# Two moves in a graph-network kernel: tanh ahead of the next strip's copies, features behind the last row sums

## The chip, the cores and the metric

The kernel runs on one core of one Trainium2 chip. The metric is the device time of one execution in microseconds. All data are float32.

## The reference

```python
def reference(x, adj, ...):            # x 8192x64, adj 8192x8192
    h = relu(layernorm(x))
    # layer 0: MLP and diffusion over the graph
    u = tanh(concat([h, t]) @ W1 + b1) @ W2 + b2
    hb = h @ B.T
    x = x + u + adj @ hb - adj.sum(1, keepdims=True) * hb
    # layer 1: attention with 8 heads of 8, masked by -1e10 * (1 - adj)
    h = relu(layernorm(x))
    feats = h @ W
    scores = leaky_relu(a_self[:, None] + a_neigh[None, :]) - 1e10 * (1 - adj)
    x = x + relu(softmax(scores) @ feats + bias)
    return x
```

The mask leaves of each softmax only the neighbour with the largest entry of adj in that row, when its lead is large enough. The kernel therefore looks for the largest entry of each row and gathers one row of feats; a slow general path, not taken with these inputs, stands behind a flag.

## The kernel before

adj is given transposed in 128 chunks of 2 MB. A strip is 512 rows of the output, 16 strips in all, each with 8 chunks, which SyncE loads into a ring of four slots. PE reads each chunk twice: `products` (L715, 8 matmuls of 512 columns) multiplies it with the normalised x into the PSUM bank `acc`, and `sums` (L723, 8 more) multiplies it with a block of ones into `row_sums`. DVE folds the chunk into running maxima. In the profile a float32 matmul appears as two instructions, so the sums of two chunks are x32 in the timeline, and the products of four chunks x64.

What belongs to a strip after its last chunk is done inside the next strip. For strip s PE's program (`strip`, L780 to L808) is, in this order: wait for rows_copied of strip s - 1; sums of chunks 0 and 1; turn_maxima and turn_sums of strip s - 1 (turn_sums, L738, waits for rows_copied, acc_copied and hid_done); products of 0 and 1; products and sums of 2 and 3; sums of 4 and 5; turn_h1(s - 1); products of 4 and 5; products of 6 and 7 (gives acc_full); features(s - 1), which waits for h1_t; sums of 6 and 7; mlp_hidden(s), which fills ps_hid for tanh. PE works in program order.

ScalarE's program for a strip is `finish_strip` (L410 to L431): copy acc to acc_sb once acc_full is there (gives acc_copied), copy row_sums to row_sb once all sums are done (gives rows_copied), tanh(s) into hidden (gives hid_done), then copy the turned sums, prepare h_strip for the next strip's mlp_hidden, take the square root of the variance, relu of the turned h1 into h1_t, copy feats from PSUM once `features` is done, and store them with a DMA issued from ScalarE (L431). Tanh and the square root need different tables, so each strip has two loads of tables (1.28 us each). ScalarE also works in program order: `finish_strip` runs 15 times in a loop and a last time behind it.

DVE does the residual and the layer norm of strip s - 1 between its chunks 3 and 5 (`residual`, L555, `scale_h1`, L579), searches the largest class and, from rows that POOL gathers, the largest candidate. Behind the last strip a chain of residual, search and gathers ends the kernel.

The orders are written out by hand; no planner takes part.

Of the kernel before, what the change touches and what calls it, by code (L numbers as in the profile page):

```python
# [51 lines left out]
def build(nc, x, adj, adj_t, w1, w1_t, b1, t_in, w2, b2, b_t, w_gat, w_gat_t, att_self, att_neigh, bias, out):  # L52
    with ExitStack() as ctx:
# [176 lines left out]
        def slot(n):  # L230
            return ring[:, (n % RING) * CB * W:(n % RING + 1) * CB * W]
# [133 lines left out]
        @block.scalar  # L365
        def _(act):
            act.wait_ge(pool_const, 12)

            def square(g):
                act.wait_ge(pro_centred, g + 1)  # L370
                if g >= 2:
                    act.wait_ge(pro_var, g - 1)
                act.activation(squares[g % 2][:, :], x_pb[:, g * CB:(g + 1) * CB, :].rearrange("p b d -> p (b d)"),
                               ACT.Square).then_inc(pro_squared, 1)

            def deviation(g):
                act.wait_ge(pro_var, g + 1)
                act.activation(pstat[:, 3, g * CB:(g + 1) * CB], pstat[:, 2, g * CB:(g + 1) * CB], ACT.Sqrt,
                               bias=eps[:, :], scale=1.0 / D).then_inc(pro_std, 1)

            def place(g):

                act.wait_ge(pro_turned, g + 1)
                for half, src in enumerate(pro_banks):
                    act.copy(h_by_block[:, g * (CB // TB) + half], src).then_inc(pro_h, 1)

            for g in range(NC + 2):
                if g < NC:
                    square(g)
                if g >= 2:  # L390
                    place(g - 2)
                if g < NC:
                    deviation(g)
            act.wait_ge(w_ext_ready, 1)
            for k in range(2):
                half = slice(k * D, (k + 1) * D)
                act.copy(w_ext[half, k * FA + D:(k + 1) * FA], ps_feat[half, 0, 0:2 * HEADS]).then_inc(w_ext_done, 1)

            def tanh(s):
                act.wait_ge(hid_ready, s + 1)  # L400
                act.activation(hidden[:, :], ps_hid[:, :], ACT.Tanh, bias=hid_bias[:, 3:4])\  # L401
                    .then_inc(hid_done, 1)

            def strip_h(s):

                for k in range(2):
                    act.copy(h_strip[k * D:(k + 1) * D, :].rearrange("d (m q) -> d m q", q=P),  # L407
                             h_by_k[:, 2 * k:2 * k + 2, bass.ds(s * P, P)]).then_inc(strip_h_done, 1)

            def finish_strip(s, last=False):  # L410

                act.wait_ge(acc_full, s + 1)
                act.copy(acc_sb[:, :], acc[0][:, :]).then_inc(acc_copied, 1)
                act.wait_ge(pe_chunk, s * NC + NC)
                act.copy(row_sb[:, :], row_sums[:, :]).then_inc(rows_copied, 1)
                tanh(s)
                act.wait_ge(acc_turned, s + 1)
                act.copy(acc_tq[:, :, :], ps_acc[:, :, 0:D + 1]).then_inc(acc_tq_done, 1)  # L418
                if not last:
                    strip_h(s + 1)  # L420
                act.wait_ge(var_done, s + 1)
                act.activation(stat[:, 3, :], stat[:, 2, :], ACT.Sqrt, bias=eps[:, :], scale=1.0 / D)\  # L422
                    .then_inc(std_done, 1)
                act.wait_ge(h1_turned, s + 1)
                act.activation(h1_t[:, :], (ps_hid if last else ps_turn)[:, 0:W // 2], ACT.Relu).then_inc(h1_t_done, 1)  # L425
                act.wait_ge(feat_ready, s + 1)
                act.copy(feats[:, bass.ds(s * (TB * FA), TB * FA)],  # L427
                         ps_feat[:, :, :].rearrange("q t f -> q (t f)")).then_inc(feat_done, 1)
                act.wait_ge(feat_done, s + 1)
                dst = feats_by_q[:, bass.ds(s, 1), :].rearrange("q a (k d) -> q (a k) d", d=D)  # L430
                act.dma_start(dst, feats_v[:, bass.ds(s * TB, TB), 0:D]).then_inc(feat_stored, 16)  # L431

            act.wait_ge(pro_h, 2 * NC)
            strip_h(0)
            act.wait_ge(dve_const, 4)
            with act.Fori(0, S - 1) as s:
                finish_strip(s)
            finish_strip(S - 1, last=True)

            act.wait_ge(flag_done, 1)  # L440
            general = act.value_load(flag[0:1, 0:1], min_val=0, max_val=1)
            with act.If(general != 0):
                with act.Fori(0, NB * HEADS) as n:
                    act.wait_ge(gen_max, n + 1)
                    act.activation(h_t[:, :], h_t[:, :], ACT.Exp, bias=gap[:, 1, 0:1], accum_out=gap[:, 2, 0:1])\
                        .then_inc(gen_exp, 1)
# [255 lines left out]
        def _(pe):  # L702
# [9 lines left out]
            def arrived(s, c):  # L712
                pe.wait_ge(chunk_in[c % RING], s * (16 * NC // RING) + 16 * (c // RING + 1))

            def products(c):  # L715

                for b in range(CB):
                    at = (b % 2) * D
                    last = pe.matmul(acc[0][at:at + D, :], x_pb[:, c * CB + b, :], slot(c)[:, b * W:(b + 1) * W],  # L719
                                     start=(c == 0 and b < 2), stop=(c == NC - 1 and b >= CB - 2))  # L720
                return last

            def sums(c):  # L723

                for b in range(CB):
                    at = (b % 4) * QUAD
                    last = pe.matmul(row_sums[at:at + QUAD, :], ones_cols[:, :], slot(c)[:, b * W:(b + 1) * W],  # L727
                                     start=(c == 0 and b < 4), stop=(c == NC - 1 and b >= CB - 4))
                return last

            def mlp_hidden(s):
                pe.wait_ge(strip_h_done, 2 * s + 2)
                for k in range(2):
                    last = pe.matmul(ps_hid[:, k * (W // 2):(k + 1) * (W // 2)], w1_sb[:, k * HID:(k + 1) * HID],  # L734
                                     h_strip[:, :], start=True, stop=True)
                last.then_inc(hid_ready, 1)
# [22 lines left out]
            def turn_maxima(s):  # L759
                pe.wait_ge(runmax_done, s + 1)  # L760
                for k in range(TB):
                    last = pe.transpose(ps_turn[:, k * P:(k + 1) * P], runmax[:, k * P:(k + 1) * P], ident[:, :])  # L762
                last.then_inc(runmax_turned, 1)
# [9 lines left out]
            def features(s):  # L773
                pe.wait_ge(h1_t_done, s + 1)
                for m in range(2):
                    last = pe.matmul(ps_feat[:, 2 * m:2 * m + 2, :].rearrange("q t f -> q (t f)"),  # L776
                                     h1_t[:, m * P:(m + 1) * P], w_ext[:, :], start=True, stop=True)
                last.then_inc(feat_ready, 1)

            def strip(s):  # L780

                pe.wait_ge(rows_copied, s)
                for c in (0, 1):
                    arrived(s, c)
                    sums(c)
                turn_maxima(s - 1)
                turn_sums(s - 1)
                for c in (0, 1):
                    products(c).then_inc(pe_chunk, 1)
                for c in (2, 3):  # L790
                    arrived(s, c)
                    products(c)
                for c in (2, 3):
                    sums(c).then_inc(pe_chunk, 1)
                for c in (4, 5):
                    arrived(s, c)
                    sums(c)
                turn_h1(s - 1, ps_turn)
                for c in (4, 5):
                    products(c).then_inc(pe_chunk, 1)  # L800
                for c in (6, 7):
                    arrived(s, c)
                    last = products(c)
                last.then_inc(acc_full, 1)
                features(s - 1)
                for c in (6, 7):
                    sums(c).then_inc(pe_chunk, 1)
                mlp_hidden(s)  # L808

            pe.wait_ge(pool_const, 3)  # L810
# [22 lines left out]
            with pe.Fori(1, S) as s:  # L833
                strip(s)
# [79 lines left out]
```

## Time and profile before

| | us |
|---|---|
| median of 2 runs | 891.61 (890.93 to 892.29) |
| profiled execution | 890.93 |
| its span in the profile | 889.1 |
| busy PE | 765.8 (86%) |
| busy DVE | 728.0 (82%) |
| busy ScalarE | 130.0 (15%) |
| busy POOL | 173.9 (20%) |
| mean DMA rate | 317 GB/s |

Span and busy times are of the one profiled execution; 1.8 us of its time lie around the span. An engine's idle time costs something only where another engine waits for it.

### The profile page before, as it was taken

The numbers are of one execution on the slowest core, as the hardware profiler recorded it, in microseconds if no ns is written. First come the engines' busy times: TensorE is split into PE (matmuls) and PEld (weight loads), VectorE is DVE, ScalarE is ACT, GpSimd is POOL, SyncE is SP. The second block draws the span as 40 slices with busy tenths as digits, with TensorE's granted clock in tenths as the row PEclk, the third lists the DMA queues.
The fourth block names the chain that finished last, engine by engine and source line by source line (L and its number), as shares of the span: only waits on it lengthen the run. The fifth ranks groups of instructions, "written<-read, shape, count | busy, mean of one in ns | idle before, by whom it ended". The sixth has DMA issues, their size and how long they took to land.

```text
span 889.1 us, 13351 instructions
## 1 busy us (share of the span) xinstructions
PE 765.8 (86%) x5222; PEld 275.1 (31%) x5222; DVE 728.0 (82%) x958; ACT 130.0 (15%) x212; POOL 173.9 (20%) x160
## 2 busy tenths in 40 slices
PE   3898999999999999999999999999999999940000
PEld 1323343333333333434343434333333333320000
DVE  5889889999898989898989898989989898943111
ACT  2424011111102020202020202011111102020000
POOL 1000303030201102030303030303020110217775
PEclk9999999999999999999999999999999999975555
DMA  9796898989898989898989989898989898501221
GB/s 372 280 429 255 342 389 327 393 330 389 336 387 364 382 342 386 332 391 335 386 337 383 371 348 392 328 392 328 392 328 392 359 384 352 221 17 40 52 58 43
DMA packets 37261, 281.48 MB, mean 317 GB/s; under 512 B 14336, under 2 KB 18560, under 8 KB 20736
## 3 DMA queue, kind: packets, MB, share of 16 engines
q1 hardware_dynamic: 24704, 275.02, 76.8%
q0 software_dynamic: 4096, 4.20, 2.0%
q10 hardware_dynamic: 8448, 2.10, 1.0%
q8 instruction: 7, 0.11, 0.1%
q14 instruction: 6, 0.05, 0.0%
HBM read 277.10 MB, written 4.19 MB: 316 GB/s over the span
## 4 chain that ended last, share of the span: by engine, by line
PE 83%; POOL 7%; SPq 4%; issue 3%; DMA 1%; DVE 1%; ACT 1%; POOLq 0%; ACTq 0%; DVEq 0%
PE acc L719 48%; PE row_sums L727 25%; POOL gathered L359 7%; SPq L256 4%; PE ps_hid L734 2%; PE ps_feat L776 1%; PE ps_xb L755 1%; PE ps_acc L748 1%; PE ps_turn L762 1%; DMA ring<-in_adj_t 1%; PE ps_acc L753 1%; PE ps_acc L751 1%; PE ps_turn L769 1%; POOL cand L350 0%; DMA gathered<-feats_dram,best 0%
## 5 line engine op out<-in xcount | busy, mean ns | idle before, releaser
L719 PE MATMUL acc<-ring,x_pb 128*64 128x512 f32 x2048 | 448.3, 594 | 0.0
L727 PE MATMUL row_sums<-ring,ones_cols 128*32 128x512 f32 x2048 | 234.3, 602 | 18.6 <-DMA ring<-in_adj_t 18.6
L505 DVE TENSOR_TENSOR max_lo<-max_lo,ring 128x2048 f32<-128x2048 f32 x96 | 219.7, 2288 | 37.5 <-DMA ring<-in_adj_t 36.7
L719 PEld LDWEIGHTS acc<-ring,x_pb 128*64 128x64 f32 x2048 | 143.8, 137 | 282.7 <-issue 280.9
L506 DVE TENSOR_TENSOR max_hi<-max_hi,ring 128x2048 f32<-128x2048 f32 x96 | 219.7, 2288 | 0.0
L350 POOL DMA_INDIRECT cand<-in_adj,cls_row x64 | 77.1, 1205 | 650.5 <-DVE cls_row L535 635.8
L727 PEld LDWEIGHTS row_sums<-ring,ones_cols 128*32 128x32 f32 x2048 | 61.6, 111 | 164.0 <-issue 159.2
L359 POOL DMA_INDIRECT gathered<-feats_dram,best x64 | 63.3, 989 | 19.5 <-issue 19.5
L643 DVE TENSOR_TENSOR gathered<-gathered,bias_row 128x512 f32<-128x512 f32 x8 | 5.6, 695 | 68.1 <-DMA gathered<-feats_dram,best 68.1
L427 ACT COPY feats<-ps_feat 128x320 f32 (+1 forms) x16 | 6.8, 426 | 216.4 <-PE ps_feat L776 216.4
L512 DVE TENSOR_TENSOR max_lo<-max_lo,max_hi 128x2048 f32<-128x2048 f32 x16 | 36.7, 2293 | 2.0
L500 DVE TENSOR_TENSOR max_lo<-ring 128x2048 f32<-128x2048 f32 x16 | 36.7, 2292 | 2.0
L341 POOL TENSOR_TENSOR x_tq<-x_tq,b_row 128x256 f32 x16 | 31.0, 1937 | 37.0 <-DMA bias_row<-in_bias 36.8
L502 DVE TENSOR_TENSOR max_hi<-ring 128x2048 f32<-128x2048 f32 x16 | 36.5, 2284 | 0.0
L422 ACT ACTIVATE stat<-stat,eps 128x4 f32<-128x4 f32 x16 | 4.8, 298 | 176.2 <-DVE stat L577 176.2
L734 PE MATMUL ps_hid<-h_strip,w_sb 128*128 128x256 f32 x64 | 19.0, 421 | 3.0 <-ACT h_strip L407 3.0
L425 ACT ACTIVATE h_t<-ps_turn 128x256 f32<-128x256 f32 x15 | 5.8, 384 | 104.4 <-PE ps_turn L769 104.4
L401 ACT ACT_TABLE_LOAD x16 | 20.5, 1283 | 0.3
L422 ACT ACT_TABLE_LOAD x16 | 20.5, 1283 | 0.3
L514 DVE TENSOR_TENSOR max_lo<-max_lo 128x1024 f32<-128x1024 f32 x16 | 19.6, 1225 | 0.5
L530 DVE FIND_INDEX8 idx_cls<-top_cls,ps_turn 128x8 uint32<-128x128 f32 x64 | 17.4, 290 | 0.3 <-issue 0.3
L418 ACT COPY acc_tq<-ps_acc 128x260 f32<-128x260 f32 x16 | 6.0, 376 | 75.5 <-PE ps_xb L755 75.5
(95 smaller groups left out, 415.6 us busy)
## 6 DMA issues: line engine op xcount, KB each, us to landing
ring<-in_adj_t SPq DMA_DIRECT2D x128, 2048.0 KB, 9.3
x_tq<-in_x SPq DMA_DIRECT2D x1, 2048.0 KB, 31.0
feats_dram<-feats ACTq DMA_DIRECT2D x16, 128.0 KB, 2.6
out<-gathered SPq DMA_DIRECT2D x8, 256.0 KB, 2.2
x_pb<-in_x SPq DMA_DIRECT2D x1, 1536.0 KB, 7.8
cand<-in_adj,cls_row POOLq DMA_INDIRECT x64
gathered<-feats_dram,best POOLq DMA_INDIRECT x64, 2.4
x_pb<-in_x SPq DMA_DIRECT2D x1, 512.0 KB, 4.6
```

The lines of the kernel that those rows point to most:

```text
L256: sp.dma_start(dst, src).then_inc(consts_in, 16)
L341: pool.tensor_tensor(x1, x1, b2_row[:, :].unsqueeze(1).to_broadcast([P, TB, D]), ALU.add).then_inc(x_b2_done, 1)
L350: pool.indirect_dma_start(out=cand[:, k, :], out_offset=None, in_=classes, in_offset=bass.IndirectOffsetOnAxis(ap=cls_row[:, k:k + 1], axi ...
L359: pool.indirect_dma_start(out=gathered[:, t, :], out_offset=None, in_=feats_dram, in_offset=bass.IndirectOffsetOnAxis(ap=best[:, t:t + 1], ...
L500: dve.tensor_tensor(max_lo[:, :], lo, hi, ALU.max).then_inc(hi_done, 1)
L502: dve.tensor_tensor(max_hi[:, :], lo, hi, ALU.max).then_inc(hi_done, 1)
L505: dve.tensor_tensor(max_lo[:, :], max_lo[:, :], lo, ALU.max).then_inc(lo_done, 1)
L506: dve.tensor_tensor(max_hi[:, :], max_hi[:, :], hi, ALU.max).then_inc(hi_done, 1)
L512: dve.tensor_tensor(max_lo[:, :], max_lo[:, :], max_hi[:, :], ALU.max).then_inc(fold, 1)
L719: last = pe.matmul(acc[0][at:at + D, :], x_pb[:, c * CB + b, :], slot(c)[:, b * W:(b + 1) * W], start=(c == 0 and b < 2), stop=(c == NC - ...
L727: last = pe.matmul(row_sums[at:at + QUAD, :], ones_cols[:, :], slot(c)[:, b * W:(b + 1) * W], start=(c == 0 and b < 4), stop=(c == NC - 1 ...
L734: last = pe.matmul(ps_hid[:, k * (W // 2):(k + 1) * (W // 2)], w1_sb[:, k * HID:(k + 1) * HID], h_strip[:, :], start=True, stop=True)
```

## The change

tanh leaves `finish_strip`. tanh(0) stands ahead of the loop, and tanh(s + 1) behind `finish_strip(s)`, at the end of the loop's body. On PE, features(s - 1) stands behind the row sums of chunks 6 and 7, directly ahead of mlp_hidden(s). Nothing else changes.

```diff
@@ def finish_strip(s, last=False):
                 act.copy(acc_sb[:, :], acc[0][:, :]).then_inc(acc_copied, 1)
                 act.wait_ge(pe_chunk, s * NC + NC)
                 act.copy(row_sb[:, :], row_sums[:, :]).then_inc(rows_copied, 1)
-                tanh(s)
                 act.wait_ge(acc_turned, s + 1)
                 act.copy(acc_tq[:, :, :], ps_acc[:, :, 0:D + 1]).then_inc(acc_tq_done, 1)
                 if not last:
@@ ScalarE's main program
             act.wait_ge(pro_h, 2 * NC)
             strip_h(0)
             act.wait_ge(dve_const, 4)
+            tanh(0)
             with act.Fori(0, S - 1) as s:
                 finish_strip(s)
+                tanh(s + 1)
             finish_strip(S - 1, last=True)
@@ PE's strip(s)
                     last = products(c)
                 last.then_inc(acc_full, 1)
-                features(s - 1)
                 for c in (6, 7):
                     sums(c).then_inc(pe_chunk, 1)
+                features(s - 1)
                 mlp_hidden(s)
```

## Rows read from the trace of the kernel before

**Rows 1.** Page, part 4: shares of the span of the chain that ended last.
```profile
PE 83%; POOL 7%; SPq 4%; issue 3%; DMA 1%; DVE 1%; ACT 1%; POOLq 0%; ACTq 0%; DVEq 0%
```

**Rows 2.** Windows: stretch, length, busy us of each engine, granted clock, DMA share, GB/s.
```profile
81.00:792.00 711.00, 704.63 (x4876) 253.25 (x4868) 648.59 (x838) 101.20 (x168) 102.62 (x75) 1.00 0.87 348
```

**Rows 3.** Waits: who waited for whom, us in total, times, longest.
```profile
ACT feats L427 <- PE ps_feat L776: 216.4, 16, 14.3
...
PE row_sums L727 <- DMA ring<-in_adj_t: 18.6, 2, 14.1
```

**Rows 4.** Timeline of PE, end of one strip: start, length, instructions merged by line.
```profile
402.13 0.81 PE L776 MATMUL ps_feat<-w_ext,h_t 128*128 128x160 f32 x4
402.87 3.64 PE L727 MATMUL row_sums<-ring,ones_cols 128*32 128x512 f32 x32
406.44 1.13 PE L734 MATMUL ps_hid<-h_strip,w_sb 128*128 128x256 f32 x4
407.50 3.64 PE L727 MATMUL row_sums<-ring,ones_cols 128*32 128x512 f32 x32
...
448.99 0.81 PE L776 MATMUL ps_feat<-w_ext,h_t 128*128 128x160 f32 x4
```

**Rows 5.** Timeline of ScalarE at the same place.
```profile
403.06 0.43 ACT L427 COPY feats<-ps_feat 128x320 f32 x1 [14.33 <-PE ps_feat L776]
403.69 0.57 ACTq L431 DMA_DIRECT2D feats_dram<-feats  x1
404.66 0.59 ACT L413 COPY acc_sb<-acc 128x512 f32<-128x512 f32 x1 [1.17 <-issue]
406.58 0.59 ACT L415 COPY row_sb<-row_sums 128x512 f32<-128x512 f32 x1 [1.33 <-PE row_sums L727]
407.18 1.28 ACT L401 ACT_TABLE_LOAD   x1
408.48 0.69 ACT L401 ACTIVATE hidden<-ps_hid,hid_bias 128x512 f32<-128x512 f32 x1
```

**Rows 6.** Timeline of PE and ScalarE, end of the last strip.
```profile
777.01 0.81 PE L776 MATMUL ps_feat<-w_ext,h_t 128*128 128x160 f32 x4
...
778.57 0.57 ACTq L431 DMA_DIRECT2D feats_dram<-feats  x1
...
779.32 0.59 ACT L413 COPY acc_sb<-acc 128x512 f32<-128x512 f32 x1 [0.95 <-ACT feats L427]
...
783.36 0.69 ACT L401 ACTIVATE hidden<-ps_hid,hid_bias 128x512 f32<-128x512 f32 x1
...
784.19 0.69 PE L748 MATMUL ps_acc<-fold_rows,row_sb 128*64 128x64 f32 x16 [1.30 <-ACT hidden L401]
```

**Rows 7.** Timeline of PE, then of ScalarE, between the first strip and the second.
```profile
73.69 0.29 PE L827 MATMUL ps_feat<-att_diag,w_gat_t_sb 64*64 64x16 f32 x4
76.96 2.04 PE L734 MATMUL ps_hid<-h_strip,w_sb 128*128 128x256 f32 x4 [2.98 <-ACT h_strip L407]
78.94 4.19 PE L727 MATMUL row_sums<-ring,ones_cols 128*32 128x512 f32 x32
...
76.84 0.59 ACT L413 COPY acc_sb<-acc 128x512 f32<-128x512 f32 x1
77.33 0.59 ACT L415 COPY row_sb<-row_sums 128x512 f32<-128x512 f32 x1
```

**Rows 8.** Timeline of PE in the first strip, then windows with the granted clock.
```profile
46.62 3.26 PE L727 MATMUL row_sums<-ring,ones_cols 128*32 128x512 f32 x16 [4.53 <-DMA ring<-in_adj_t]
...
54.39 1.92 PE L727 MATMUL row_sums<-ring,ones_cols 128*32 128x512 f32 x16
...
47.00:49.00 2.00, 2.00 (x12) 0.39 (x8) 2.00 (x2) 0.30 (x1) 0.00 (x0) 0.50 1.03 442
77.00:80.00 3.00, 3.00 (x12) 1.50 (x16) 2.82 (x3) 2.89 (x4) 0.00 (x0) 0.50 1.01 431
783.00:786.00 3.00, 1.81 (x50) 1.78 (x51) 0.00 (x0) 1.03 (x2) 0.00 (x0) 1.00 0.00 0
```

## The prediction

> **What bounds the kernel now.** I read the chain that ended last first. It runs on PE for 83% of the span, nearly all of it in the big products and row sums, with short pieces of POOL only at the end [rows 1]. The stretch in which all strips but the first run confirms it: PE is busy 704.63 of 711 us at full clock, so it idles 6.4 us there; DVE has 648.59 us, DMA a share of 0.87 [rows 2]. The waits say the same: PE waits for an arriving chunk twice in the run, 18.6 us in all, both in the first strip, while ScalarE waits 216.4 us for the features matmul, about 14 us in each strip [rows 3]. So a strip lasts what PE's matmuls last: 448.99 - 402.13 = 46.86 us [rows 4]. Whatever stops PE adds to the time, 15 times over.
>
> PE does stop nowhere at a strip's end, but the margin is thin. The last two sums start at 402.87, mlp_hidden at 406.44, the next strip's sums (which wait for rows_copied) at 407.50 [rows 4]. ScalarE's copy of the row sums runs 406.58 to 407.17, under mlp_hidden, and is done 0.33 us before PE could go on. Table load and tanh follow from 407.18 to 409.17, under the next 3.57 us of row sums; only turn_sums needs them [rows 5]. ScalarE thus does its two long jobs after it has released PE.
>
> **The change, part by part.** *PE's move.* features(s - 1) goes behind the row sums of chunks 6 and 7. The same instructions run, so PE's own work is unchanged. Chunks 6 and 7 are released 0.74 us earlier (402.87 - 402.13), which is worth nothing, as PE waits for no chunk after the first strip [rows 3]. The features matmul now ends later: 402.13 + 3.57 = 405.70 start, 0.81 long, end 406.51, instead of 402.94. That is 3.57 us later, and what hung on it before (feature copy, store) was hidden: PE needed nothing of it. mlp_hidden still starts at 406.44 and ends at 407.57; the next sums could start at 407.50 as before.
>
> *ScalarE's move.* tanh(s + 1) now stands behind the feature copy and its store and ahead of the two copies of the next strip. It needs mlp_hidden, which stands last in PE's strip. Queued behind it are acc_copied and rows_copied; PE's next strip begins with a wait for rows_copied. So the accumulator copy, which ran under the sums (404.66), and the row copy, which ran under mlp_hidden, both move behind the end of the features matmul, with feature copy, DMA issue, table load and tanh ahead of them. The cover is gone, and what is left on the path is, from the end of features on PE [rows 5 to 7]:
> 0.12 to the start of the feature copy (402.94 to 403.06); 0.43 the copy; 0.20 to the store's issue (403.49 to 403.69); 0.57 the issue; 0.18 to the next instruction (779.14 to 779.32, in the last strip, where no loop-back follows the store); 1.28 table load; 0.02 to tanh (408.46 to 408.48); 0.69 tanh; 1.08 both copies back to back (76.84 to 77.92, where they overlap by 0.10); 0.14 to PE (784.05 to 784.19). The sum is 4.71 us. From 406.51 PE goes on at 411.22 instead of 407.50: a stall of 3.72 us. The store's descriptor handling gives the two ends: in other strips 0.40 us lie behind the issue (404.26 to 404.66), where the loop goes back. That branch now comes after tanh; I take it as run through while table load and tanh work (exposed, the stall is 3.94), and a copy may start 0.10 before tanh ends, as copies do (3.62). I take 3.72, between them.
>
> What else is late next: nothing of DVE or the transfers, since every one of their waits on PE moves with it, and both had room [rows 2]; POOL waits for DVE alone. The feature store lands later, but only the gathers at the end need it.
>
> How often: PE's strips 2 to 15 begin with a row copy that stands behind a tanh, 14 times: 14 x 3.72 = 52.1 us.
>
> *First strip.* tanh(0) waits at the loop's door for mlp_hidden(0), which ends at 79.00. Both copies ran at 76.84 and 77.33, before it; now: 79.00 + 0.12 + 0.69 + 1.08 + 0.14 = 81.03 instead of 78.94 [rows 7]: 2.1 us. The table load is done in the wait ahead.
>
> *Last strip.* Before, PE waited 1.30 us for tanh and began turn_sums at 784.19 [rows 6]. After: features start at 777.01 + 3.57, end at 781.39, and 4.71 later is 786.10: 1.9 us. All behind it (residual, class search, the candidates' gather, the final gathers) is one chain, so all of it counts.
>
> *The clock.* The trace shows what a gap can do. PE idled 4.53 us ahead of 46.62, and the granted clock stood at 0.50 (1.2 GHz) behind it: 16 row sums took 3.26 instead of 1.92 us, 1.34 lost. It idled 2.98 us ahead of 76.96, behind light work, and again the clock was 0.50: mlp_hidden took 2.04 instead of 1.13, the next 32 sums 4.19 instead of 3.64, 1.46 lost [rows 4, 7, 8]. It idled 1.30 us ahead of 784.19, and the clock stayed at 1.00 [rows 6, 8]. So a fall costs about 1.4 us and then heals in the dense work. The new gap, 407.57 to 411.22, is 3.65 us: between 1.30 without a fall and 4.53 with one, nearer the latter, and behind dense work, unlike the one of 2.98. No row settles it, so the bounds are no fall (0) and a fall each time (15 x 1.4 = 21 us); I take 6 falls in 10: 15 x 0.6 x 1.4 = 12.6 us.
> The Trainium skill (TensorE: Matmul & The Clock Gate, section "HAM oscillation — how this bites in real kernels") tells of a kernel whose waits of some microseconds in each loop turn throttled PE again in every turn. By that rule every gap here costs; it speaks against the change, and the two rows above agree with it. It stands below as a rival with its own sum.
>
> Sum: 52.1 + 2.1 + 1.9 + 12.6 = 68.7 us over the profiled execution's 890.93 us (span 889.1 and 1.8 around it), that is 959.6 us; the median shown, 891.61, lies 0.7 above that execution, so the base adds nothing to the range that matters.
>
> One more rule I weighed. The rows show the table load starting 0.01 us behind a copy and tanh 1.30 us after that start [rows 5]. The Trainium skill (ScalarE: Activation LUTs, section "What ACT_TABLE_LOAD costs") adds a drain of about 1.38 us to each load. By an estimate from that page the 14 strips would be 19 us longer, 979 us; the rows have no such drain, so I count none.
>
> **The rivals.**
> *A, the clock falls at every stall.* For it: both gaps of 2.98 and 4.53 us were followed by 0.50. Against: the 2.98 one had light work ahead. 890.93 + 56.1 + 21 = 968.0 us. This is the case of the clock rule above.
> *B, the clock never falls*, since dense work stands on both sides of 3.65 us. 890.93 + 56.1 = 947.0 us.
> *C, the table load leaves the path*: it needs nothing of PE, and ScalarE waits 14 us ahead of the feature copy. If it were issued there, 1.30 us go from each stall, 14 x 1.30 = 18.2: 941.4 us. Against: in both places where loads stand now they come directly ahead of the wait of their own activation, which is here behind the store.
> *D, not slower*: the stall is taken back because PE would have waited for the adj_t transfers anyway; chunks keep landing in the ring while PE stands, and PE then runs without them in its way. It decides where PE's waits for chunks reach 3.7 us in each strip. Then even the last strip's wait of 1.30 could go: 889.6 us. For it: DMA is at 0.87. Against: PE's whole idle time in 15 strips is 6.4 us, no wait for a chunk in it, so there is nothing to give back.
> *E, something drains* ahead of a table load once a DMA issue, not a copy, precedes it: as much as a load itself, 1.3 us in each strip, 18 us more: 978 us. No row shows that order of instructions.
>
> **How the numbers follow.** Forecast (clock falls in part of the stalls) 0.52, its own range 950 to 967; A 0.20; B 0.15; C 0.07; D 0.03; E 0.03. The range goes from B with every stall at its low end less a little (947.0 - 14 x 0.10 = 945.6, widened to 943 toward C) to A with the loop-back exposed and somewhat dearer falls (968.0 + 14 x 0.22 = 971.1, to 975). A measurement tells from no change what exceeds 2%, 17.8 us. Every case but D is slower by more; D is split into 0.02 within and 0.01 faster.
>
> **What would show it.** In the profile after: PE's waits gain row_sums behind ScalarE's row_sb copy, about 14 times, 3.6 to 3.8 us each; ScalarE's order at the strip's end is feats, store, table load, hidden, acc_sb, row_sb without gaps; the chain shows ScalarE with some 4.5 us in each strip; the clock row shows dips in places; the strip lasts 50.6 us without a fall and about 52 with one. Wrong it would be if PE's row sums start within 1 us of mlp_hidden's end, if the table load stands ahead of the feature copy, if PE waits mainly for the ring, or if the dips are absent or after every stall.

## The result, and the profile after

The changed kernel takes 976.65 us (median of 2 runs, 976.37 to 976.94) against 891.61: a ratio of 1.0954, interval 1.0908 to 1.1001. Slower was forecast, and the stall that was forecast is there, but the time lies 17 us above the 959.6 forecast and outside the range of 943 to 975: the prediction was wrong in size, and the clock's term is what it had too small. The profiled execution took 975.15 us, its span is 973.3 us.

The page of the changed kernel, in the same order as before: engines, granted clock, chain by engine.

```profile
PE 793.6 (82%) x5222; PEld 281.2 (29%) x5222; DVE 727.3 (75%) x958; ACT 126.8 (13%) x212; POOL 140.1 (14%) x160
...
PEclk9998989999998999998999999999999899985555
...
PE 77%; POOL 7%; issue 5%; ACT 4%; SPq 4%; ACTq 1%; DMA 1%; DVE 1%; POOLq 0%; DVEq 0%
```

The chain answers to [rows 1]: PE's share fell from 83% to 77%, and ScalarE (ACT) rose from 1% to 4%. PE is busy 27.8 us longer (765.8 before) with the same 5222 matmuls. So two things happened: PE stands still more, and it works more slowly at times. Its waits, who waited for whom, total, times, longest:

```profile
PE row_sums L728 <- ACT row_sb L415: 54.2, 15, 3.8
...
PE row_sums L728 <- DMA ring<-in_adj_t: 19.7, 2, 14.2
```

The first line is new; the second is 1.1 us more than it was [rows 3], in the first strip, where the change does nothing. One strip's end on PE, then on ScalarE, answers to [rows 4, 5]:

```profile
439.75 3.64 PE L728 MATMUL row_sums<-ring,ones_cols 128*32 128x512 f32 x32
443.32 0.81 PE L777 MATMUL ps_feat<-w_ext,h_t 128*128 128x160 f32 x4
443.96 1.03 PE L735 MATMUL ps_hid<-h_strip,w_sb 128*128 128x256 f32 x4
448.62 6.45 PE L728 MATMUL row_sums<-ring,ones_cols 128*32 128x512 f32 x32 [3.63 <-ACT row_sb L415]
...
501.80 5.34 PE L728 MATMUL row_sums<-ring,ones_cols 128*32 128x512 f32 x32 [3.63 <-ACT row_sb L415]
...
553.86 5.04 PE L728 MATMUL row_sums<-ring,ones_cols 128*32 128x512 f32 x32 [3.63 <-ACT row_sb L415]
```

```profile
444.25 0.43 ACT L426 COPY feats<-ps_feat 128x320 f32 x1 [17.90 <-PE ps_feat L777]
444.88 0.57 ACTq L430 DMA_DIRECT2D feats_dram<-feats  x1
445.55 1.28 ACT L401 ACT_TABLE_LOAD   x1 [0.87 <-ACT feats L426]
446.84 0.69 ACT L401 ACTIVATE hidden<-ps_hid,hid_bias 128x512 f32<-128x512 f32 x1
447.43 0.58 ACT L413 COPY acc_sb<-acc 128x512 f32<-128x512 f32 x1
447.89 0.60 ACT L415 COPY row_sb<-row_sums 128x512 f32<-128x512 f32 x1
```

Features end at 444.13 (443.32 + 0.81), and the pieces of the chain follow each other with no more between them than the small steps that the prediction counted, until PE goes on at 448.62: 4.49 us, a stall of 3.63 in the record. Then the 32 row sums, 3.64 us before [rows 4], take 6.45, 5.34 or 5.04 us; these three values repeat over the strips. The windows of the same place (columns as in [rows 2]) show why:

```profile
448.00:455.00 7.00, 6.38 (x32) 1.40 (x32) 5.18 (x3) 0.49 (x2) 0.00 (x0) 0.55 0.86 351
455.00:490.00 35.00, 35.00 (x242) 12.92 (x240) 27.02 (x47) 3.04 (x6) 4.53 (x5) 1.00 0.75 302
```

The granted clock is 0.55 on average right behind the stall, that is mostly 1.2 GHz, and 1.00 in the rest of the strip. DVE (75% of the span, 82% before) and the transfers (a share of 0.86 and 0.75 in these windows, 0.87 before) have more room, and PE waits for no chunk behind the first strip: they set nothing.

**Where 84.2 us of span went.** From the first features matmul to the last one lie 862.58 - 129.29 = 733.29 us, before 777.01 - 120.97 = 656.04: 77.25 us more in 14 strips, 5.52 each. The slower row sums are 28.0 of it (the sum of the 14 entries less 14 x 3.64), the rest, 49.3, is 14 stalls at 3.52 net (3.63 in the record, less what features and mlp_hidden save by standing together: 1.67 us, 1.80 before).

PE's timeline has the ends of these stretches, first of the kernel before, then of the changed one (777.01 stands in [rows 6]):

```profile
120.97 0.81 PE L776 MATMUL ps_feat<-w_ext,h_t 128*128 128x160 f32 x4
...
129.29 0.81 PE L777 MATMUL ps_feat<-w_ext,h_t 128*128 128x160 f32 x4
...
862.58 0.81 PE L777 MATMUL ps_feat<-w_ext,h_t 128*128 128x160 f32 x4
```

The features matmul stands 3.57 us later in its strip than before, which has to be taken out at both ends. Ahead of the first one lie 129.29 - 120.97 - 3.57 = 4.75 us: 1.27 from the prologue, which ran that much longer in this execution (mlp_hidden(0) at 78.23, before at 76.96) and which the change doesn't touch, and 3.48 at the first stall, of which 2.63 are the later start of the row sums and 0.84 their slower run (5.03 us, 4.19 before). Behind the last one lie 2.2 us.

### The profile page after: what moved, and what is told of

It is laid out like the page before. It is cut to its first block, busy times and chain, and to the rows that moved or that the text cites. A ratio compares the mean times of both kernels' runs of the same rounds, so it can differ in the third digit from the quotient of the medians.

```text
span 973.3 us, 13367 instructions
## 1 busy us (share of the span) xinstructions
PE 793.6 (82%) x5222; PEld 281.2 (29%) x5222; DVE 727.3 (75%) x958; ACT 126.8 (13%) x212; POOL 140.1 (14%) x160
## 3 DMA queue, kind: packets, MB, share of 16 engines
HBM read 277.10 MB, written 4.19 MB: 289 GB/s over the span
## 4 chain that ended last, share of the span: by engine, by line
PE 77%; POOL 7%; issue 5%; ACT 4%; SPq 4%; ACTq 1%; DMA 1%; DVE 1%; POOLq 0%; DVEq 0%
PE acc L720 44%; PE row_sums L728 26%; POOL gathered L359 6%; SPq L256 3%; PE ps_feat L777 1%; ACT hidden L401 1%; ACTq L430 1%; PE ps_xb L756 1%; PE ps_acc L749 1%; PE ps_turn L763 1%; ACT row_sb L415 1%; PE ps_acc L752 1%; PE ps_acc L754 1%; DMA ring<-in_adj_t 1%; ACT acc_sb L413 1%
## 5 line engine op out<-in xcount | busy, mean ns | idle before, releaser
L728 PE MATMUL row_sums<-ring,ones_cols 128*32 128x512 f32 x2048 | 263.3, 664 | 74.0 <-ACT row_sb L415 54.2
L350 POOL DMA_INDIRECT cand<-in_adj,cls_row x64 | 61.1, 954 | 768.0 <-DVE cls_row L536 753.3
L728 PEld LDWEIGHTS row_sums<-ring,ones_cols 128*32 128x32 f32 x2048 | 67.0, 120 | 252.4 <-issue 246.6
L341 POOL TENSOR_TENSOR x_tq<-x_tq,b_row 128x256 f32 x16 | 14.0, 872 | 37.5 <-DMA bias_row<-in_bias 37.2
L735 PE MATMUL ps_hid<-h_strip,w_sb 128*128 128x256 f32 x64 | 16.8, 386 | 3.0 <-ACT h_strip L407 3.0
## 6 DMA issues: line engine op xcount, KB each, us to landing
x_tq<-in_x SPq DMA_DIRECT2D x1, 2048.0 KB, 30.9
```

The lines of the kernel that those rows point to most:

```text
L350: pool.indirect_dma_start(out=cand[:, k, :], out_offset=None, in_=classes, in_offset=bass.IndirectOffsetOnAxis(ap=cls_row[:, k:k + 1], axi ...
```

## The experiments

All times are medians beside fresh runs of the kernel before on the same chip (889.95 to 891.75 us).

**One move at a time.** First PE's move alone:

```diff
--- before
-                features(s - 1)
                 for c in (6, 7):
                     sums(c).then_inc(pe_chunk, 1)
+                features(s - 1)
```

> The features matmul alone is moved behind the last row sums; tanh stays where it was. Then ScalarE's feature copy, store and loop-back (0.43 + 0.20 + 0.57 + 0.40) and both copies (1.06) stand behind features, but no table load and no tanh: PE should idle about 1.96 us ahead of each strip's first sums. Theory (ScalarE's order makes the stall, the clock adds to it where the gap is long): 14 x 1.86 = 26 us and 1.9 at the end, 919 to 920 us if a gap of 2 us leaves the clock alone, 947 if it falls there too. Rival (tanh alone does the harm, the features matmul can move freely): 892 us.

Measured 938.17 us, ratio 1.0519 (1.0484 to 1.0553). The wait is there, 29.1 us in 14 times, two of them from PE's timeline:

```profile
476.89 1.03 PE L734 MATMUL ps_hid<-h_strip,w_sb 128*128 128x256 f32 x4
479.98 3.64 PE L727 MATMUL row_sums<-ring,ones_cols 128*32 128x512 f32 x32 [2.06 <-ACT row_sb L415]
...
528.77 5.34 PE L727 MATMUL row_sums<-ring,ones_cols 128*32 128x512 f32 x32 [2.06 <-ACT row_sb L415]
```

2.06 us for 1.96 expected. The row sums behind it took 5.34 us in 9 of the 14 strips and 3.64 in 5: the clock falls behind a gap of only 2 us, but not always. The granted clock says the same: 1.00 from 477 to 485 us, around the first of the two, and 0.81 from 526 to 535 us, around the second. The rival falls: the features matmul can't move freely, because the feature copy, the store and the loop-back hang behind it and the two copies behind these. Then ScalarE's move alone:

```diff
--- after
                 last.then_inc(acc_full, 1)
+                features(s - 1)
                 for c in (6, 7):
                     sums(c).then_inc(pe_chunk, 1)
-                features(s - 1)
```

> tanh alone is moved; features stays ahead of the last row sums, so feature copy, store and table load run under these sums. What is left behind mlp_hidden is tanh and both copies: 0.08 + 0.59 + 1.06 + 0.13 = 1.86 us idle in each strip, 14 x 1.86 = 26 us, and 3.5 us in the first strip. Theory: 921 us if the clock stays, 949 if it falls in each strip as in the changed kernel. Rival (the two moves are independent and add up, e1 and e2 sharing the 85 us): the extras of e1 and e2 sum to 85 us; by the theory without falls they sum to 57 or less, by one with falls to more than 100.

Measured 925.44 us, ratio 1.0395 (1.0372 to 1.0418). Here the table is loaded under the row sums, and what is left behind mlp_hidden is tanh and the copies, as ScalarE's timeline shows:

```profile
470.78 1.28 ACT L401 ACT_TABLE_LOAD   x1 [0.88 <-ACT feats L426]
474.02 0.69 ACT L401 ACTIVATE hidden<-ps_hid,hid_bias 128x512 f32<-128x512 f32 x1 [1.96 <-PE ps_hid L735]
474.61 0.58 ACT L413 COPY acc_sb<-acc 128x512 f32<-128x512 f32 x1
475.08 0.60 ACT L415 COPY row_sb<-row_sums 128x512 f32<-128x512 f32 x1
```

PE idled 1.82 us in each strip, and the clock fell in 3 of 14. The extras over the kernel before are 48.2 and 35.5 us, in sum 83.7, which is the rival's number (85): the two moves do add up, nearly. My bounds, 57 or over 100, were for falls in no strip or in all, and neither came. The stalls add because both moves put pieces into one queue: 2.06 and 1.82 against 3.63 together. That the times add as well is partly chance: the slower row sums are 15.3 us (9 falls) and 5.1 us (3 falls) apart, 28.0 together, and the rest makes up for it, 63.3 us apart and 57 together.

**The clock by itself.** Matmuls whose result nobody reads keep PE at work in the stall, on an unused PSUM bank; what ScalarE does, and when PE may go on, stays:

```diff
--- after
                 mlp_hidden(s)
+                for k in range(7):
+                    pe.matmul(acc[1][0:D, :], x_pb[:, 0, :],
+                              x_pb[:, 0:CB, :].rearrange("p b d -> p (b d)"), start=True, stop=True)
```

> The changed kernel with 7 idle-time matmuls of 512 columns into the unused bank acc[1] behind mlp_hidden, about 3.1 us, shorter than the stall of 3.63. Nobody reads their result. Theory (the row sums behind the stall are slow because the clock fell in the gap): granted clock 1.00 in all strips, 32 row sums back at 3.64 us, stall still there, 976.65 - 28 = 948 to 950 us. Rival (they are slow because ScalarE's copies and the ring's transfers compete with them, or the stall itself is the whole loss): the row sums stay at 5.0 to 6.5 us and the time at 976.

Measured 983.56 us (1.1046, 1.1026 to 1.1066). The time misses, for a reason of mine, while the row sums do what the theory said, in PE's timeline:

```profile
447.85 6.22 PE L811 MATMUL acc<-x_pb 128*64 128x512 f32 x14
454.00 3.64 PE L728 MATMUL row_sums<-ring,ones_cols 128*32 128x512 f32 x32
```

The 14 rows took 6.15 us, 0.44 each; the kernel's products pace at 0.22 (13.88 us for 64). What differs in the program is that the products write the two halves of the columns in turn and all the unread matmuls the same half, but no run changes this alone, so the reason is not shown. The 7 unread matmuls outlast the stall by 2.5 us in each strip. With 2 of them instead of 7:

> The changed kernel with 2 such matmuls only, 0.9 us, so PE idles about 2.7 us ahead of the row sums in place of 3.63, and nothing else changes. It tells how the fall depends on the gap: 976 us if the clock still falls in each strip (a gap of 2.7 us is enough), 948 to 950 if in none, between them if in some. The stall by itself costs the same in all cases.

Measured 945.77 us, ratio 1.0620 (1.0601 to 1.0640). As each such matmul takes 0.89 us, the gap left is 1.77, not 2.7 (PE's timeline, then the window around it):

```profile
484.35 1.93 PE L811 MATMUL acc<-x_pb 128*64 128x512 f32 x4
488.05 3.64 PE L728 MATMUL row_sums<-ring,ones_cols 128*32 128x512 f32 x32 [1.77 <-ACT row_sb L415]
```

```profile
481.00:492.00 11.00, 9.23 (x67) 3.36 (x60) 9.33 (x7) 3.36 (x5) 0.00 (x0) 1.00 0.94 367
```

No fall in any of the 14 strips, the clock at 1.00 in this window through the gap, the row sums at 3.64 us, and 30.9 us less than the changed kernel (29.0 by the spans, 29.2 by what each lies above the kernel before beside it), though PE has more to do and the stall ends as late. That is the clock's part, 28.0 by the row sums; ScalarE's copies and the ring's transfers stand in the same places here, so they didn't slow the row sums. A fill that fits the stall:

```diff
--- the kernel with the fill
-                for k in range(7):
+                for k in range(4):
```

> The changed kernel with 4 unread matmuls behind mlp_hidden. In the two runs before such a matmul took 0.89 us (both of its rows in the same half of the columns), so 7 of them were 6.2 us, longer than the stall, and 2 were 1.85 us. 4 of them, 3.55 us, just fill the stall of 3.63. Theory (the stall by itself 14 x 3.5, the clock the rest): no fall in any strip but the first, row sums at 3.64 us, the time of the run with 2 such matmuls, 945.8 us, within 1.5 us, as PE is either idle or busy with them until row_sb comes. Rival (the 2 matmuls helped in another way, by shifting work between halves): another time than 945.8.

Measured 946.9 us (1.0622, 1.0603 to 1.0641), 1.1 us from the run with 2. And with `range(1)`:

> The changed kernel with 1 unread matmul, 0.89 us: PE idles about 2.75 us. The stall's length end to end stays 3.63. Theory (a gap of about 2 us is where the clock begins to fall, above it it falls each time): falls in all strips, 970 to 977 us. Rival (dense work right behind mlp_hidden counts, whatever gap follows): about 946 us, as with 2.

Measured 958.8 us (1.0748, 1.0725 to 1.0771). The gap was 2.63 us, and the clock fell in 8 of 14 strips. Both answers miss; it lies between, and not where the other gaps of this size lie (below). The count is that of the profiled execution, which took 962.8 us; the other three took 956.4 to 959.5. At about 1.65 us a fall they had some 4 to 6 falls, an estimate: the same kernel doesn't fall equally often each time.

**The pieces of the stall.** The table loads go where tanh is replaced:

```diff
--- after
-                act.activation(hidden[:, :], ps_hid[:, :], ACT.Tanh, bias=hid_bias[:, 3:4])\
+                act.activation(hidden[:, :], ps_hid[:, :], ACT.Relu, bias=hid_bias[:, 3:4])\
```

> The changed kernel with Relu in place of Tanh (the hidden layer's values change), so no strip loads a table. Theory: the load of 1.28 us leaves the stall, which goes from 3.63 to 2.33 us: 14 x 1.30 = 18.2 us, and 1.3 us each in the first and the last strip, 976.65 - 20.8 = 956 us if the clock still falls in each strip at the same price; 928 us if a gap of 2.3 us leaves the clock alone. As it fell in most strips behind gaps of 2.06 us, I expect 950 to 957. Rival (tables are hidden, the load runs under something else): 976.

Measured 943.76 us (1.0592, 1.0570 to 1.0614). The stall is 2.36 us, so the load was fully on the path; the clock fell in 11 strips at 1.70 us each, 18.7 us in all against 28.0 in the changed kernel. These 9.3 us are most of why the time is below the 950 to 957 expected. PE's timeline has:

```profile
484.59 5.34 PE L728 MATMUL row_sums<-ring,ones_cols 128*32 128x512 f32 x32 [2.36 <-ACT row_sb L415]
```

The store behind the next strip's copies (`store` holds the wait for feat_done and the DMA; the first strip is taken out of the loop for it):

```diff
--- after
                 act.copy(row_sb[:, :], row_sums[:, :]).then_inc(rows_copied, 1)
+                if not first:
+                    store(s - 1)
...
-                act.wait_ge(feat_done, s + 1)
-                dst = feats_by_q[:, bass.ds(s, 1), :].rearrange("q a (k d) -> q (a k) d", d=D)
-                act.dma_start(dst, feats_v[:, bass.ds(s * TB, TB), 0:D]).then_inc(feat_stored, 16)
+                if last:
+                    store(s)
```

> The changed kernel with the store of the features issued behind the next strip's two copies. 0.20 + 0.57 + 0.15 us leave the path ahead of the table load. Theory: the stall goes from 3.63 to about 2.7 us, 14 x 0.92 = 13 us less: 963 us with the clock falling in each strip, 935 with it never falling. Rival (the store's issue costs nothing, being ScalarE's queue work beside the engine): 976.

Measured 958.04 us (1.0752, 1.0733 to 1.0771). The stall is 2.78 us, 0.85 less, and the clock fell in all 14 strips at 1.70 us. The issue still takes its 0.57 us, but it cost the path something only where it stood ahead of the table load: now it is issued while ScalarE works on other instructions, even ahead of the copies that stand before it in the program, as ScalarE's timeline shows:

```profile
488.29 0.43 ACT L433 COPY feats<-ps_feat 128x320 f32 x1 [17.90 <-PE ps_feat L785]
488.73 1.28 ACT L401 ACT_TABLE_LOAD   x1
489.74 0.57 ACTq L413 DMA_DIRECT2D feats_dram<-feats  x1
490.02 0.69 ACT L401 ACTIVATE hidden<-ps_hid,hid_bias 128x512 f32<-128x512 f32 x1
```

This kernel with one unread matmul (the diff is that of the fill, with `range(1)`):

> The kernel with the store behind the copies (stall 2.78 us, the clock fell in all 14 strips, 958.0 us) and one unread matmul behind mlp_hidden, which leaves a gap of about 1.8 us. Theory: the stall stays 2.78 end to end, the clock falls in 0 to 3 strips as in the two runs with gaps of 1.8 us, and 11 to 14 times 1.70 us come back: 934 to 939 us. Rival (the price of a stall hangs on its length end to end): 958.

Measured 933.17 us (1.0472, 1.0456 to 1.0489). The gap is 1.78 us, the clock falls in none of the 14 strips, and 24.9 us come back, for 14 x 1.70 = 23.8. The rival falls: the clock's price is not in the stall's length end to end. PE's timeline of this kernel:

```profile
479.23 3.64 PE L736 MATMUL row_sums<-ring,ones_cols 128*32 128x512 f32 x32 [1.78 <-ACT row_sb L420]
```

**The first strip.** Its stall was 3.17 us for the 2.03 that the prediction's terms make (81.03 less 79.00). ScalarE's timeline of the changed kernel:

```profile
77.25 0.83 ACT L407 COPY h_strip<-h_t 64x256 f32<-64x256 f32 x2
79.75 1.28 ACT L401 ACT_TABLE_LOAD   x1 [1.66 <-PE ps_hid L735]
81.05 0.69 ACT L401 ACTIVATE hidden<-ps_hid,hid_bias 128x512 f32<-128x512 f32 x1
```

Two waits stand ahead of this tanh, for dve_const and for hid_ready. In the trace the table load waits for ps_hid, which mlp_hidden(0) writes, and begins only when it has ended. I infer that of two waits one goes with the load and the other with the activation.

```diff
--- after
+            act.wait_ge(dve_const, 4)
             strip_h(0)
-            act.wait_ge(dve_const, 4)
             tanh(0)
```

> The changed kernel with the wait for dve_const set ahead of strip_h(0). In the changed kernel the first table load carried the wait for mlp_hidden(0) and began only at its end; with one wait left between the copies and tanh, the wait goes with tanh itself. Theory: the table is loaded during mlp_hidden(0), the first strip's stall goes from 3.17 to 1.9 us, and the time by 1.3 us or somewhat more, to 975 us. Rival (the load waits for PE in any case): 3.17 and 976.65.

ScalarE's load and PE's mlp_hidden and row sums in this kernel:

```profile
78.22 1.28 ACT L401 ACT_TABLE_LOAD   x1
...
78.35 1.12 PE L735 MATMUL ps_hid<-h_strip,w_sb 128*128 128x256 f32 x4 [2.97 <-ACT h_strip L407]
81.31 6.00 PE L728 MATMUL row_sums<-ring,ones_cols 128*32 128x512 f32 x32 [1.84 <-ACT row_sb L415]
```

The load ran under mlp_hidden and the stall was 1.84 us, so the second wait is shown to be the cause. The time says little: 973.64 us, with a ratio (1.0917, 1.0901 to 1.0934) whose interval overlaps the changed kernel's (1.0908 to 1.1001). Of the 1.33 us that the stall lost, 0.97 came back in the row sums, 6.00 instead of 5.03 us: the granted clock was 0.50 from 79.5 to 85 us in both kernels, so the shorter wait brought more of them into the slow stretch.

**The wait at the very end.** In the kernel before only the last strip made PE wait for tanh [rows 6]:

```diff
--- before
                 act.copy(acc_sb[:, :], acc[0][:, :]).then_inc(acc_copied, 1)
+                if last:
+                    act.activation(tmp[0:1, 0, 0:1], eps[0:1, :], ACT.Tanh)
```

> The kernel before with one tanh of a single element, result unread, behind the accumulator copy of the last strip alone, so that the table is loaded while ScalarE waits for the last row sums. Theory: the wait of 1.30 us ahead of the last turn_sums goes away, at most 0.1 us of row copy slips: 890.3 us against 891.6, a ratio of 0.9985, hard to tell from 1 by the time; the trace should show the wait gone. Rival (the last wait is no part of what ends last): the wait gone and the span of 889.1 unchanged.

Measured 890.15 us (median of 12 runs) against 891.45 (of 17) beside it, a ratio of 0.9983 (0.9975 to 0.9992). That is a gain of 0.17%, far below the 2% that this document counts as a change, though the interval leaves out 1. The rival is answered by the same medians and not by one span: the spans have a median of 888.4 us against 889.6, but single ones spread over 3 us in either kernel. The wait did not go away as expected; it shrank from 1.30 to 0.43 us, and what is left is tanh itself behind mlp_hidden (PE's timeline):

```profile
783.64 0.69 PE L750 MATMUL ps_acc<-fold_rows,row_sb 128*64 128x64 f32 x16 [0.43 <-ACT hidden L401]
```

## Why the prediction was wrong

- *PE bounds the kernel, and a wait at the strip's start is paid in each strip.* Right: 14 stalls and a first one.
- *The chain behind features, 4.71 us, stall 3.72.* Right: 4.49, and 3.52 net, 49.3 us where 52.1 were forecast. The high end that I kept for the loop-back was not reached: nothing lies between tanh and the copy, which start 0.59 us apart. Two of its parts were checked by an edit: the load 1.27 (3.63 less 2.36), the store 0.85.
- *First strip 2.1 us.* Undersized: 3.48. The table load, taken as done in the wait ahead, stood behind the wait and cost 1.3; slower row sums cost 0.84; and mlp_hidden(0) was 0.6 us shorter in this execution.
- *Last strip 1.9 us.* Near, with luck: 2.2. PE went on 1.6 us later, the clock fell here too (granted 0.50 from 867.8 to 870 us, and PE's work there took 1.3 us more), and the chain behind it was 0.7 us shorter in this execution.
- *The clock: 6 falls in 10 at 1.4 us, 12.6 us.* This is the step that failed. It fell behind 14 of 14 stalls, which the prediction had named as a sign of being wrong, and cost 2.0 us each (28.0), 15 us more than I took. Both factors were too low, the share because I placed 3.65 us between a gap of 1.30 without a fall and one of 4.53 with one and discounted the fall behind 2.98, which was the nearest row. The price was too low because I took it from two falls, 1.34 and 1.46 us; a fall costs 1.40, 1.70 or 2.81 behind gaps that are all 3.63 long, and only the first of these is near the rows of before. Why there are three prices is not shown. Rival A had the share right, not the price.
- *Rivals.* B (no fall) and D (stall absorbed by transfers) are refuted by the granted clock and by PE's waits; C (load off the path) by the timeline; E and the page's drain too: the load follows the DMA issue in 0.10 us and tanh follows the load's end in 0.01 us, so no drain shows. The Trainium skill (ScalarE: Activation LUTs, section "What ACT_TABLE_LOAD costs") gives 1.38 us for the drain; the measurement decides here, and taking the load away saved 1.27 us in all.
- *The rule on the clock* (the Trainium skill, TensorE: Matmul & The Clock Gate, section "HAM oscillation — how this bites in real kernels") told of a fall in every turn of a loop in which PE waits some microseconds. At the stall of 3.63 us the trace agrees, 14 of 14, so the rule deserved more than 0.20; at 1.82 to 2.63 us the clock fell in some strips only.

In the span the terms that moved are -2.8 us (stalls), +1.4 (first strip), +0.3 (last strip) and +15.4 (the clock), together 14.3 of the 15.5 us between the 68.7 forecast and the 84.2 measured; the remainder is the longer prologue of this execution, 1.27.

## What to carry to other kernels

An engine off the critical path is idle 85% of the time here and still decides: what counts is what stands ahead of the instruction that the bound engine waits for. Keep the release (the PSUM copies) first, and put long work, table loads and DMA issues behind it. In this kernel a wait of about 2 us or more on PE had to be priced with the slower clock behind it (at 3.63 us, 28.0 us on top of 49.3); where the wait can't go, unread matmuls in it brought that part back, as long as they didn't outlast it.

## What the runs showed of the hardware

How often the clock fell, by the gap in the 14 strips, each row one profiled execution of one kernel:

| gap on PE, us | falls of 14 | lost in the row sums per fall, us |
|---|---|---|
| 0 to 0.22 (fills of 4 and 7) | 0 | |
| 1.77 (fill of 2) | 0 | |
| 1.78 (store behind, fill of 1) | 0 | |
| 1.82 (tanh alone) | 3 | 1.70 |
| 2.06 (features alone) | 9 | 1.70 |
| 2.36 (no tables) | 11 | 1.70 |
| 2.63 (fill of 1) | 8 (4 to 6 in the others, estimated above) | 1.5 to 3.0 |
| 2.78 (store behind) | 14 | 1.70 |
| 3.63 (the change) | 14 | 1.40, 1.70, 2.81 |

I had not expected falls at 2 us. The share rises with the gap with one exception, 2.63, and what decides in a single strip was not settled: in the same kernel, with gaps equal to 0.01 us, some strips fall and others don't. The falls are not scattered, though: with no tables every fourth strip kept its clock, with the fill of 1 every second one from the fourth stall on, and the changed kernel's three prices come in turn. This speaks for the moment at which a gap comes, beside its length, but no run here moves the gap alone.

Matmuls with a 64-column operand that all write the same half of the columns paced at 0.44 us per row of 512 columns; the products, which alternate the halves, at 0.22. In the kernel with the store behind the copies, ScalarE's DMA issue (489.74) ran ahead of a tanh (490.02) and of the copies that stand before it in the program.
